# The last row's sigmoid exponential on ScalarE, and another order of the steps around it

## What was changed

`own_sigmoid` on ScalarE makes exp(-z - b3) for the last row, straight from z with a negated bias made once at the start; `minus_z` on VectorE and `sigmoid_pow` (e to the power of -z - b3) on GpSimd are no longer called for that row. In the last stage five steps stand elsewhere in their engine's list: `differences` ahead of the scatter on GpSimd; `sums` ahead of the key transposes and `warp` ahead of the last two query transposes on TensorE; `take_h` likewise on ScalarE; `scan` ahead of `query_norm` and `moments1` ahead of `take_m` on VectorE.

```diff
@@ GpSimd, ending
+                differences(LAST, PRIOR)
                 scatter(PRIOR - 1, PRIOR - 2)
-                sigmoid_pow(LAST, PRIOR)
-                differences(LAST, PRIOR)
                 norm1(LAST, PRIOR)
@@ ScalarE
+            def own_sigmoid(b, prev):
+                act.wait_ge(s_prep, N_PREP)
+                after(act, c_s, prev, 2)
+                after(act, c_z, b, TJ)
+                nc.scalar.activation(sg[:, 1], z[:], ACT.Exp, bias=b3n[:, 0:1], scale=-1.0).then_inc(c_sig.sem, 1)
@@ ScalarE, ending
                 gelu2(LAST, 5)
+                own_sigmoid(LAST, PRIOR)
                 key_exp(PRIOR, PRIOR - 1, 3)
                 take_kt(PRIOR, PRIOR - 1, 0)
                 take_kt(PRIOR, PRIOR - 1, 1)
                 take_kt(PRIOR, PRIOR - 1, 2)
                 take_qt(PRIOR, PRIOR - 1, 0)
                 take_ctx(PRIOR, PRIOR - 1)
+                take_h(LAST, PRIOR)
                 take_qt(PRIOR, PRIOR - 1, 1)
                 take_qt(PRIOR, PRIOR - 1, 2)
-                take_h(LAST, PRIOR)
@@ TensorE, ending
                 keys(PRIOR, PRIOR - 1, 3)
                 keep_clock()
+                sums(LAST, PRIOR)
                 k_transposed(PRIOR, PRIOR - 1, 0)
                 k_transposed(PRIOR, PRIOR - 1, 1)
                 k_transposed(PRIOR, PRIOR - 1, 2)
-                sums(LAST, PRIOR)
                 q_transposed(PRIOR, PRIOR - 1, 0)
                 context(PRIOR, PRIOR - 1)
+                warp(LAST, PRIOR)
                 q_transposed(PRIOR, PRIOR - 1, 1)
                 q_transposed(PRIOR, PRIOR - 1, 2)
-                warp(LAST, PRIOR)
                 fold(PRIOR, PRIOR - 1, LAST)
@@ VectorE, setup
+                vec.tensor_scalar(b3n[:], b3r[:], -1.0, None, ALU.mult).then_inc(s_prep, 1)
@@ VectorE, ending
                 dot3(LAST, PRIOR, 5)
-                minus_z(LAST, PRIOR)
                 key_max(PRIOR, PRIOR - 1, 3)
+                scan(LAST, PRIOR)
                 query_norm(PRIOR, PRIOR - 1)
-                scan(LAST, PRIOR)
                 lengths(LAST, PRIOR)
                 warp_weights(LAST, PRIOR)
                 probability(PRIOR - 1, PRIOR - 2)
                 key_sum(PRIOR, PRIOR - 1)
+                moments1(LAST, PRIOR)
                 take_m(PRIOR, PRIOR - 1)
-                moments1(LAST, PRIOR)
                 normal1(LAST, PRIOR)
```

More of the change, by code:

```diff
@@ L118, in audio_tower @@
         b3r = sb("b3r", [TP, 1])
+        b3n = sb("b3n", [TP, 1])
         nwc = sb("nwc", [C, 1])
@@ L1585, in setup @@
                 vec.tensor_scalar(onr[:], onr[:], ROOT_C, None, ALU.mult).then_inc(s_prep, 1)
-                dve.wait_ge(s_prep, 7)
+                vec.tensor_scalar(b3n[:], b3r[:], -1.0, None, ALU.mult).then_inc(s_prep, 1)
+                dve.wait_ge(s_prep, 8)
                 vec.tensor_copy(Wqh[:], Wqf).then_inc(s_prep, 1)
-                dve.wait_ge(s_prep, 8)
+                dve.wait_ge(s_prep, 9)
                 vec.tensor_tensor(Wql[:], Wqf, Wqh[:], ALU.subtract).then_inc(s_prep, 1)
@@ L2225 @@
 N_WR = 11
-N_PREP = 9
+N_PREP = 10
 _INS = ['x', 'x_t', 'L0_tok_W1', 'L0_tok_b1', 'L0_tok_W2', 'L0_tok_b2', 'L0_tok_W3', 'L0_tok_b3', 'L0_attn_norm_w',
```

## The computation

```python
h = gelu(features @ W1 + b1)
h = gelu(h @ W2 + b2)
new_lens = sigmoid((h @ W3 + b3)[..., 0])                  # one length per token
new_lens = new_lens / sum(new_lens, axis=1) * (Tq / 2)
cs = cumsum(new_lens, axis=1)
P = maximum(cs[:, :, None] - arange(Tq / 2), 0.0)          # then differences of P: the weights
Xnew = interp_weights @ features                           # the warped row
h = Xnew
h = h + attention(layernorm(h))                            # queries, keys, values of the row
h = h + routed_experts(layernorm(h))
```

## Baseline

| what | before |
|---|---|
| time, median of 3 (lowest to highest) | 397.97 us (397.36 to 399.09) |
| span of the profiled execution, first to last instruction | 396.6 us |
| mean granted TensorE clock | 0.993 |
| TensorE (PE) busy | 376.3 us, 95% |
| VectorE (DVE) busy | 332.4 us, 84% |
| ScalarE (ACT) busy | 227.5 us, 57% |
| GpSimd (POOL) busy | 144.2 us, 36% |

### One profiled run, no edit

The page is one execution under the profiler, slowest core; times in us unless marked ns, Lnnn a source line. Parts: engine busy times, 40 slices in busy tenths (PEclk is TensorE's granted clock), DMA queues, the critical chain, the costliest instruction groups (busy, mean ns, idle before and its releaser), DMA issues. The chain is left out here.

```text
span 396.6 us, 7950 instructions
## 1 busy us (share of the span) xinstructions
PE 376.3 (95%) x2706; PEld 327.8 (83%) x2706; DVE 332.4 (84%) x897; ACT 227.5 (57%) x431; POOL 144.2 (36%) x192
## 2 busy tenths in 40 slices
PE   8899989999999999999999999999999979999992
PEld 7677868898889889988888888888888869998892
DVE  3587759969897989799898989898998974988896
ACT  4643449816991599249933894389636832683200
POOL 6101200122177216821583148403830641106880
PEclk9999999999999999999999999999999989999998
DMA  7796002000200030002000200100000061241134
GB/s 222 190 230 231 2 1 75 11 2 27 59 2 20 3 84 2 21 1 84 2 22 1 84 3 14 52 2 2 16 7 0 16 174 32 66 135 31 39 82 128
DMA packets 16358, 21.58 MB, mean 54 GB/s; under 512 B 4882, under 2 KB 11880, under 8 KB 15886
## 3 DMA queue, kind: packets, MB, share of 16 engines
q1 hardware_dynamic: 12350, 18.30, 16.5%
q0 software_dynamic: 2880, 2.35, 2.5%
q10 hardware_dynamic: 1088, 0.42, 0.4%
HBM read 14.40 MB, written 6.62 MB: 53 GB/s over the span
## 5 line engine op out<-in xcount | busy, mean ns | idle before, releaser
L1073 PE MATMUL psB<-W2h,h1l 128*125 128x512 f32 x192 | 77.8, 405 | 1.4 <-DVE h1l L1603 0.8
L1075 PE MATMUL psB<-W2h,h1h 128*125 128x512 f32 x192 | 75.8, 395 | 0.0
L1074 PE MATMUL psB<-W2l,h1h 128*125 128x512 f32 x192 | 75.6, 394 | 0.0
L681 ACT ACTIVATE h2b<-h2b 125x512 f32<-125x512 f32 x48 | 30.1, 628 | 32.4 <-DVE h2b L1614 32.1
L1073 PEld LDWEIGHTS psB<-W2h,h1l 128*125 128x125 f32 x192 | 35.6, 185 | 9.4 <-DVE h1l L1603 1.1
L1075 PEld LDWEIGHTS psB<-W2h,h1h 128*125 128x125 f32 x192 | 35.6, 185 | 8.8
L1074 PEld LDWEIGHTS psB<-W2l,h1h 128*125 128x125 f32 x192 | 35.7, 186 | 7.3
L670 ACT ACTIVATE h<-psA,b1c 128x376 f32<-128x376 f32 x64 | 35.5, 579 | 8.3 <-PE psA L1044 8.0
L1614 DVE TENSOR_TENSOR h2b<-psB,b2r 125x512 f32<-125x512 f32 x48 | 32.9, 687 | 8.4 <-PE psB L1075 8.1
L535 POOL TENSOR_TENSOR sg<-euler,sg 125x6 f32<-125x6 f32 x8 | 11.8, 1481 | 65.6 <-DVE sg L1628 65.6
L595 POOL DMA_INDIRECT slot_x<-xf,idx_s x18 | 32.5, 1805 | 7.8 <-issue 7.8
(11 more groups left out here) (263 smaller groups left out, 972.0 us busy)
## 6 DMA issues: line engine op xcount, KB each, us to landing
xTf<-in_x_t SPq DMA_DIRECT2D x16, 187.5 KB, 2.6
xt<-in_x SPq DMA_DIRECT2D x8, 336.0 KB
slot_x<-eb_parts SPq DMA_DIRECT2D x2, 960.0 KB, 13.9
basef<-in_L_tok_W SPq DMA_DIRECT2D x1, 1024.0 KB, 7.0
ewT<-in_expert_t SPq DMA_DIRECT2D x1, 1024.0 KB, 9.7
ewf<-slot_x SPq DMA_DIRECT2D x2, 480.0 KB, 6.2
h2b<-slot_x SPq DMA_DIRECT2D x2, 480.0 KB, 8.1
slot_y<-h SPq DMA_DIRECT2D x4, 240.0 KB, 2.5
```

The lines of the kernel that those rows point to most:

```text
L681: nc.scalar.activation(slot, slot, ACT.Gelu).then_inc(c_g2.sem, 1)
L1073: mm(ps, lo, W2h[:, k, :], start=k == 0, stop=False)
L1074: mm(ps, hi, W2l[:, k, :], start=False, stop=False)
L1075: last = mm(ps, hi, W2h[:, k, :], start=False, stop=k == HK - 1)
```

## Measured

The edit hardly moved the run time (-0.4%).

| what | before | after |
|---|---|---|
| time, median of 10 runs each | 398.89 us | 397.17 us (396.71 to 398.09) |
| ratio | 1 | 0.996, 95% interval 0.9946 to 0.9974 |
| span of the profiled execution | 396.6 us | 395.8 us |
| mean granted TensorE clock | 0.993 | 0.997 |
| z of the last row complete (end of VectorE's last accumulator read) | 316.17 us | 316.82 us |

The kernel became 0.4% faster (0.26 to 0.54%), that is 1.7 us of the 398.9 us; the three runs of the table further up are among the ten of the kernel before. The two profiled executions differ by only 0.8 us, because they aren't equal ahead of the change: VectorE's first step of the weight preparation waited 0.50 us for the last of 11 loads before and 1.20 us after, in a list of loads that the change doesn't touch. That step starts 0.64 us later after.

What follows compares the result with a forecast made beforehand. The prediction took the last row's warp weights A as the limit: A 3.1 us earlier, the warp about 3.3, `attend` only about 2.2, reaching the end whole. 397.97 less 2.2 gave 395.8 us, range 394.5 to 397.2.

Steps and rivals of the forecast that it cites:

- What bounds the stage: Last stage: the last row's warp weights A are the limit; A would start near 319.9 instead of 323.00, 3.1 us earlier.
- the sigmoid ready near 317.0: Last row: with the exponential on ScalarE, the sigmoid is ready near 317.0 us and the scan near 317.5.
- the prediction's 319.9: Forecast start of A in us, after query normalisation ending near 319.3 and about 0.5 us more for the lengths.
- the 2.2 us that was forecast: Forecast gain at the fold and row 6's `attend` (332.45 us before), expected to reach the end whole.
- the way from the sigmoid to A: Sigmoid near 317.0, scan near 317.5, query normalisation (1.75 us) ending near 319.3, lengths about 0.5 us, A near 319.9.
- The price of the query transposes behind the warp: TensorE: last two query transposes, about 1.0 us, follow the warp; its 3.3 us gain becomes about 2.2 at `attend`.
- The way to the other side: TensorE's clock halves while idle about 1 us for A; the warp's 4.10 us doubles, ending near 400.1; slower by over 0.5%: 0.07.
- The new order of the differences: GpSimd, last stage: the differences move into its idle time; no gain or loss was given for them.
- The number: Whole kernel: 397.97 us less 2.2 is 395.8 us, range 394.5 to 397.2.
- Faster by over 0.5%: Whole kernel: outcome given chance 0.54, against 0.39 for within 0.5% and 0.07 for slower by over 0.5%.

## Review

### Why the prediction was half right

The main cause of the measured outcome: the last row's exponential is done 1.91 us sooner after z (the sigmoid's input, complete), and nearly half of what the warp gains by that and by the new order is given back, since two query transposes now stand between the warp and the attention products of row 6. These products, from which TensorE has almost no idle time until about 350 us, start 16.28 us after z before the change and 14.78 us after it. The 1.50 us add up from the rows:

- The exponential is done 1.91 us sooner (3.61 us after z before, 1.70 after). GpSimd's power had waited until 1.11 us after z, behind the last scatter issue, and had then taken 2.50 us beside VectorE's query normalisation (1.38 us in the kernel with the new order alone, where VectorE stood idle).
- From the exponential to the start of A, the warp weights, it is 0.48 us less (3.22 and 2.74 us): VectorE's "plus one" takes 0.17 us in place of 1.51, but the lengths now wait 0.9 us for the query normalisation ahead of them.
- From there to the warp it is 0.42 us less (3.88 and 3.46 us), as TensorE's own steps, at half clock before, no longer end behind A.
- From the warp to the attention products it is 1.31 us more (5.57 and 6.88 us).

By the runs, the exponential alone, with every step in the old order, brings 0.85 us at the attention products; with the differences, the scan and the sums in their new places as well it is 2.71 us; with the warp, its copy and the moments moved ahead too, which is the whole change, 1.50 us. The new order alone, with the power kept on GpSimd, brings 0.56 us. From the attention products to VectorE's last group the distance is 58.72 to 58.78 us in all six kernels, so what is won there reaches the end. The runs measured 1.7 us (0.4%, interval 0.26 to 0.54%).

- **What bounds the stage: right, but for 0.4 us.** The prediction said that the last row's warp weights A are the limit. In a kernel that differs from the change only in that the load of ScalarE's function table doesn't wait for z, the exponential comes 0.81 us earlier, A 0.69 us earlier, and the attention products 0.69 us earlier. Before the change, though, the warp started 0.48 us after A was complete, behind transposes that TensorE had begun at half clock.
- **The step that failed: "the sigmoid ready near 317.0", 0.8 us after z.** It has no time for the table load, 1.28 us, and gives no reason; before the change the load had started ahead of z. The measured value is 1.70 us after z. The new activation waits on three semaphores; in the compiled steps two of these waits, z's among them, stand ahead of the load, and the load starts only when z is there. With z as the only wait, the load ran ahead of z, the exponential was done 0.89 us after z, A started 3.75 us after z (the prediction's 319.9 is z + 3.73), and the attention products started 14.09 us after z: a gain of 2.19 us against the 2.2 us that was forecast. That kernel took 396.40 us, 0.6% less than before. So the way from the sigmoid to A was right, and this term was too small by 0.9 us, of which 0.7 us reach the attention products. That 2.19 and 2.2 agree so closely is in part luck: in that kernel the warp starts 3.50 us earlier than before (3.3 forecast) and loses 1.31 us on the way to the attention products (1.1 forecast).
- **The price of the query transposes behind the warp: right in kind, a little too small.** The prediction held that the warp gains more (3.3 us) than the attention products (2.2 us), since the transposes now stand between them. Measured are 2.81 us at the warp and 1.50 us at the attention products, a price of 1.31 us against 1.1. What it didn't see is that this price needn't be paid: the transposes fit into the wait for A. With the warp and the moments back in the old order, and all else as in the change, the warp starts only 0.07 us later, the attention products start 1.21 us earlier and the kernel took 395.55 us, 0.84% less than before.
- **The way to the other side: didn't come.** TensorE waits 0.96 us for A, and the granted clock stays at 1.00; the warp's 36 products take 4.19 us, 4.10 before. By the prediction's own terms its price was 399.9 us (397.97 less 2.2, plus 4.1), not 400.1.
- **The new order of the differences: more than harmless.** The prediction let them move into idle time of GpSimd. With the exponential alone, in the old order, they overlap VectorE's query normalisation, which takes 3.89 us in place of 1.75, and the kernel gains 0.28%. With the differences, the scan and the sums moved besides, the attention products start 1.86 us earlier than in that kernel. The three weren't tried apart; by the rows, the 2.14 us by which the query normalisation is longer, with the scan behind it, would account for it. In the new place the differences lengthen one of VectorE's dot products from 0.68 to 0.97 us; at z this doesn't show, as from VectorE's first step of the weight preparation to z it is 292.97 us before and 292.98 us after.
- **The number.** 395.8 us was reckoned from 397.97 us, the median of three runs; ten runs gave 398.89 us. From there the forecast gain makes 396.7 us, and 397.17 us were measured, at the upper edge of the range (397.2). Faster by over 0.5% was held the likeliest; the median came out just inside 0.5%, and the interval takes in both.

On the table load, the Trainium skill, page "ScalarE: Activation LUTs", section "What ACT_TABLE_LOAD costs", gives about 1283 ns for the load and about 1380 ns of drain with it, 2.66 us in all for a switch. The rows agree on the load (1.28 us) and not on the sum: with the load freed of z, ScalarE's last gelu ended at 314.90 us and the exponential began at 316.22 us, 1.32 us for the whole switch. Here the measurement decides.

### What to carry to other kernels

When an operation moves to ScalarE, look at where its table load falls. Here no load was added; the one that the key exponentials needed came to stand behind the wait for z. Look in the compiled steps for the waits ahead of the load, and give the activation one wait only (the last one, if the others follow from it), so that the load can run ahead of the data; here that moved the attention products by 0.7 us. When a step is taken out of an engine's list, ask what its successors will now run beside: taking the power out, in the old order, moved GpSimd's differences onto VectorE's query normalisation. When a step is moved ahead on the critical engine, what it overtakes has to go into an idle gap that is still there; the two transposes had fitted into the wait for A.

### What the runs showed of the hardware

- A wait can stand ahead of the table load and not only ahead of the activation: ScalarE was idle for 0.83 us until z, and then spent 1.28 us on the load. With the wait on the activation alone the load started 0.71 us ahead of z.
- GpSimd and VectorE slowed each other where they overlapped, in the kernel with the exponential alone: VectorE's query normalisation grew by 2.14 us (3.89 in place of 1.75), about what the two differences take in the kernel before (1.52 and 0.44 us), and the second difference took 1.97 us in place of 0.44.
- TensorE's clock: before the change TensorE stood idle for 2.47 us ahead of the sums, and in the window from 323 to 324 us the granted clock was 0.50. With waits of 0.96 us (the change) and of 1.31 us (the exponential alone, 322.01 us, window below) it stayed at 1.00.

Windows of the kernel with the exponential alone (busy us of PE, PEld, DVE, ACT, POOL, then the granted clock, DMA share and GB/s):

```profile
321.00:322.00 1.00, 0.00 (x0) 0.02 (x1) 0.84 (x4) 0.43 (x1) 0.44 (x1) 1.00 0.84 225
322.00:323.00 1.00, 0.99 (x10) 0.84 (x10) 0.35 (x2) 0.00 (x0) 0.00 (x0) 1.00 0.86 229
323.00:324.00 1.00, 1.00 (x35) 1.00 (x36) 0.96 (x4) 0.59 (x1) 0.00 (x0) 1.00 0.95 213
```

TensorE had no product from 321 to 322 us, and the clock is full in all three windows.
